# One product of constants left out ahead of each tile's scores in two 16-head attentions

## The chip, the cores and the metric

The kernel runs on one core of a Trainium2 chip. The metric is the time of one execution on the device, in microseconds (us); the median of three runs is compared.

## The reference

Four layers, each with an attention over a short context and a feed-forward part, update a residual `x` of 2 x 512 x 128 in float32. The change lies in the attentions of layers 2 and 3, which have 16 heads of 8 columns; both are the same computation, and layer 2 has a mask besides (cut):

```python
def _L2_xattn_ref(q, k, v, mask, Wq, bq, Wk, bk, Wv, bv, Wo, bo):
    B, S, D, H = (2, 256, 128, 16)
    DH = D // H
    b = q.shape[0]
    def proj(x, W, bias):
        return (x @ W + bias).reshape(b, -1, H, DH).transpose(0, 2, 1, 3)
    qh, kh, vh = (proj(q, Wq, bq), proj(k, Wk, bk), proj(v, Wv, bv))
    scores = jnp.einsum('bhqd,bhkd->bhqk', qh, kh) / math.sqrt(DH)
    scores = jnp.where(mask, -jnp.inf, scores)
    attn = jax.nn.softmax(scores, axis=-1)
    out = jnp.einsum('bhqk,bhkd->bhqd', attn, vh)
    out = out.transpose(0, 2, 1, 3).reshape(b, -1, D)
    return out @ Wo + bo

x = x + _L2_xattn_ref(_layernorm(x, axis=-1), ctx_1024, ctx_1024, mask_Bx16xSxS2_bk1, ...)
x = x + _L2_ffn_ref(_layernorm(x, axis=-1), ...)
x = x + _L3_xattn_ref(_layernorm(x, axis=-1), ctx_1024, ctx_1024, ...)
x = x + _L3_ffn_ref(_layernorm(x, axis=-1), ...)
```

`x` here is 2 x 512 x 128 and the context has 77 rows, so the scores of one batch are 16 x 512 x 77.

## The kernel before

The program is written engine by engine; each engine runs its instructions in the order of the text and waits on semaphores for the others. The residual is cut into 8 tiles of 128 rows (4 for each batch). The stages follow each other: attention 0, its feed-forward part, attention 1, its feed-forward part, the 16-head attention of layer 2 (`attention16(0, 4)`), its quantised feed-forward part, the 16-head attention of layer 3 (`attention16(1, 6)`) and the last feed-forward part.

In `attention16` TensorE (PE) first makes the queries of both batches, then the scores of tiles 0, 1 and 2, and then goes round a loop of nine steps, `t` from 0 to 8. In step `t` it does, in this order:

- for `t` up to 4: it waits until VectorE has read the scores of tile `t + 2` out of PSUM (`s16_taken`), multiplies a matrix of ones by ones into bank 0 (`keep_warm(0, 1)`, L461; its product is never read), and makes the scores of tile `t + 3` over banks 0 to 3 (`scores`, L1091: 12 matmuls, four at a time on 32 rows each). In steps 5 to 8 other work and other products of ones into bank 2 stand in this place (the two halves' output products among them);
- the averages of tile `t - 1` (`averages`, L1122 and L1126), which wait for ScalarE's copy of the turned probabilities of that tile (`p16T_ok`) and for VectorE's division of the tile before (`o16_ok`);
- the transposes of the probabilities of tile `t` (`transposes`, L1106: eight of 128 x 128, L1111: two more of 104 rows), which wait for the exponentials (`p16_ok`);
- the turning back of the averages of tile `t - 1` (`turn_back`, L1134).

The other engines, in the same loop. VectorE (DVE): for tile `t` it reads the scores out of PSUM (L1940 with the mask in layer 2, L1944 in layer 3), takes each head's maximum (L1946), and divides the averages of tile `t - 4` (L1956, L1959). GpSimd (POOL) subtracts the maximum (L696; in layer 2 a small limit before it, L694). ScalarE (ACT), in step `t`: the exponentials of tile `t` (L1489, L1491), the copy of the averages of tile `t - 2` (L1479), and the copies of the turned probabilities of tile `t - 1` (L1502, then L1506 for the 104 rows). These last copies end with the semaphore on which PE's averages of the same tile wait. The buffer of the turned probabilities is single: the next tile's copies wait for PE's averages.

`keep_warm` is a helper that is called at 21 places of the program, so all of its products have the line L461.

Of the kernel before, what the change touches and what calls it, by code (L numbers as in the profile page):

```python
# [36 lines left out]
def build(nc, a, out):  # L37
# [27 lines left out]
    with ExitStack() as ctx:  # L65
# [392 lines left out]
        def keep_warm(at, count):  # L458

            for _ in range(count):  # L460
                nc.tensor.matmul(bank[:, at, :].rearrange("p (n m) -> p n m", n=4), ones[:],  # L461
                                 ones[:].unsqueeze(1).to_broadcast([P, 4, P]), start=True, stop=True)
# [286 lines left out]
        def _(pe):  # L749
# [322 lines left out]
            def attention16(n, k):  # L1072
# [9 lines left out]
                def scores(t):  # L1082
                    b, m = t // TPB, NT * n + t
                    pe.wait_ge(q16_ok, B * n + b + 1)
                    if t:
                        pe.wait_ge(s16_taken, m)
                    for stationary, moving in ((HI, HI), (HI, LO), (LO, HI)):
                        begin, end = stationary == moving, stationary == LO
                        for g in range(4):
                            rows = slice(32 * g, 32 * (g + 1))  # L1090
                            last = nc.tensor.matmul(bank[:, g, 0:BK * NC],  # L1091
                                                    qT[stationary][rows, b, (t % TPB) * P:(t % TPB + 1) * P],
                                                    k_blocks[moving][rows, b].rearrange("p h k -> p (h k)"),
                                                    start=begin, stop=end)
                    last.then_inc(s16_in_psum, 1)

                def transposes(t):

                    m, z = NT * n + t, t % 2
                    pe.wait_ge(p16_ok, 2 * (m + 1))  # L1100
                    if t:
                        pe.wait_ge(p16T_ok, 2 * m)
                    else:
                        pe.wait_ge(q16_ok, B * (n + 1))
                    for c in range(NPAIR):
                        last = nc.tensor.transpose(bank[:, 4 + c // 4, (c % 4) * P:(c % 4 + 1) * P],  # L1106
                                                   p16[:, z, 2 * PK * c:2 * PK * (c + 1)], ident[:])
                    last.then_inc(p16T_in_psum, 1)
                    for g in range(2):
                        first = HM * PK + LP * g  # L1110
                        last = nc.tensor.transpose(bank[0:LP, 6, g * P:(g + 1) * P], p16[:, z, first:first + LP],  # L1111
                                                   ident[:])
                    last.then_inc(p16T_in_psum, 1)

                def averages(t):

                    b, m = t // TPB, NT * n + t
                    pe.wait_ge(p16T_ok, 2 * m + 2)
                    if m >= 1:
                        pe.wait_ge(o16_ok, m)  # L1120
                    for g in range(2):
                        nc.tensor.matmul(bank[:, 7, g * P:(g + 1) * P], va_left[:, n, b, g, :], p16T[0:LP, NPAIR + g, :],  # L1122
                                         start=(g == 0), stop=False, skip_group_check=True)
                    for c in range(NPAIR):
                        g, rows = c // 4, slice(VW * (c % 4), VW * (c % 4 + 1))
                        last = nc.tensor.matmul(bank[rows, 7, g * P:(g + 1) * P], va_pair[:, n, b, c, :], p16T[:, c, :],  # L1126
                                                start=False, stop=(g == 1), skip_group_check=True)
                    last.then_inc(oT16_in_psum, 1)

                def turn_back(t):  # L1130

                    pe.wait_ge(oT16_ok, NT * n + t + 1)
                    for g in range(2):
                        last = nc.tensor.transpose(bank[:, 7, (2 + g) * P:(3 + g) * P], oT16[:, g, :], ident[:])  # L1134
                    last.then_inc(o16_in_psum, 1)

                def output_transposes(b):
                    for t in range(TPB * b, TPB * (b + 1)):
                        pe.wait_ge(o16_ok, NT * n + t + 1)
                        last = nc.tensor.transpose(bank[:, b, (t % TPB) * P:(t % TPB + 1) * P], o16[:, t, :], ident[:])  # L1140
                    last.then_inc(o16T_in_psum, 1)

                def output(b):
                    pe.wait_ge(o16T_ok, B * n + b + 1)
                    result_part(b, (3, 7)[b], lambda t: q16T[:, t // TPB, (t % TPB) * P:(t % TPB + 1) * P],
                                w16[:, n, WO, :])
# [7 lines left out]
                for t in range(NT + 1):  # L1154
                    if t + 3 < NT:
                        pe.wait_ge(s16_taken, NT * n + t + 3)
                        keep_warm(0, 1)
                        scores(t + 3)
                    elif t == NT - 3:
                        pe.wait_ge(s16_taken, NT * (n + 1))  # L1160
                        keep_warm(2, 1)
                    elif t == NT - 2:
                        output_transposes(0)
                        keep_warm(2, 1)
                    elif t == NT - 1:
                        output(0)
                        keep_warm(2, 1)
                    else:
                        keep_warm(2, 2)
                    if t:  # L1170
                        averages(t - 1)
                    if t < NT:
                        transposes(t)
                    if t:
                        turn_back(t - 1)
# [48 lines left out]
            nc.tensor.matmul(bank[:, 3, 0:P], ones[:], diag_down[:], start=True, stop=True).then_inc(w2T_in_psum, 1)  # L1224
            keep_warm(5, 3)
            attention16(0, 4)
            pe.wait_ge(wq3_ok, 3)
            pe.wait_ge(o16T_ok, B)
# [24 lines left out]
            for b in range(B):  # L1253
# [6 lines left out]
                last.then_inc(res_in_psum, 1)  # L1260
            keep_warm(3, 3)
            attention16(1, 6)
            keep_warm(5, 5)
            global_max(2, 1)
# [885 lines left out]
```

## Time and profile before

| what | us |
|---|---|
| median of 3 runs | 504.54 |
| lowest and highest run | 503.65, 505.76 |
| the profiled execution | 503.58 |
| its span, first to last instruction | 501.8 |
| PE busy (share of the span) | 428.7 (85%) |
| DVE busy | 345.4 (69%) |
| ACT busy | 257.7 (51%) |
| POOL busy | 132.3 (26%) |
| PE in products of ones (L461), all places | 72.7 |
| mean granted clock of TensorE, as a share of its full clock | 0.942 |

The profile is one execution. The busy times are unions of an engine's instructions; a matmul's recorded length holds its way through the array, so that neighbours overlap, and the distance between starts is the better measure of what one costs PE. In the trace times are in us from the first instruction. The loop of the first 16-head attention stands at 306 to 344 us, that of the second at 395 to 432 us.

### The profile page before, as it was taken

The numbers are of one execution on the slowest core, as the hardware profiler recorded it, in microseconds if no ns is written. First come the engines' busy times: TensorE is split into PE (matmuls) and PEld (weight loads), VectorE is DVE, ScalarE is ACT, GpSimd is POOL, SyncE is SP. The second block draws the span as 40 slices with busy tenths as digits, with TensorE's granted clock in tenths as the row PEclk, the third lists the DMA queues.
The fourth block names the chain that finished last, engine by engine and source line by source line (L and its number), as shares of the span: only waits on it lengthen the run. The fifth ranks groups of instructions, "written<-read, shape, count | busy, mean of one in ns | idle before, by whom it ended". The sixth has DMA issues, their size and how long they took to land.

```text
span 501.8 us, 8243 instructions
## 1 busy us (share of the span) xinstructions
PE 428.7 (85%) x2814; PEld 333.9 (67%) x2814; DVE 345.4 (69%) x767; ACT 257.7 (51%) x486; POOL 132.3 (26%) x196
## 2 busy tenths in 40 slices
PE   8989999999999999889998866998628699875095
PEld 5768989999999998679996634675214367532044
DVE  5658787777777776663338878835777883567983
ACT  3667766777766775453432133663441377225811
POOL 4530042403300000320105536682223552100000
PEclk9999999999999999998999997999957799988589
DMA  7789200000000000000000000000000000000001
GB/s 225 227 153 67 9 0 2 0 0 0 0 0 0 1 1 0 1 1 1 1 0 1 0 1 1 1 2 1 0 1 0 1 1 1 1 0 1 0 0 42
DMA packets 28456, 9.38 MB, mean 19 GB/s; under 512 B 17918, under 2 KB 27915, under 8 KB 28427
## 3 DMA queue, kind: packets, MB, share of 16 engines
q1 hardware_dynamic: 27164, 8.38, 10.2%
q10 hardware_dynamic: 1263, 0.61, 0.4%
q8 instruction: 17, 0.28, 0.3%
q14 instruction: 12, 0.10, 0.1%
HBM read 8.47 MB, written 0.52 MB: 18 GB/s over the span
## 4 chain that ended last, share of the span: by engine, by line
PE 69%; DVE 18%; issue 6%; ACT 4%; POOL 2%; POOLq 0%; DVEq 0%; ACTq 0%
PE bank L461 7%; PE bank L839 6%; PE bank L466 6%; PE bank L979 6%; PE bank L468 5%; PE bank L467 5%; PE bank L828 5%; PE bank L829 5%; PE bank L1106 3%; PE bank L860 3%; PE bank L1275 2%; PE bank L1122 2%; DVE stats L1610 2%; PE bank L1126 2%; PE bank L937 2%
## 5 line engine op out<-in xcount | busy, mean ns | idle before, releaser
L461 PE MATMUL bank<-ones 128*128 128x512 f32 x132 | 72.7, 677 | 4.9 <-POOL ident L531 1.8
L1685 DVE TENSOR_TENSOR probT_lo<-bank,probT_hi 128x512 fp32r<-128x512 f32 (+1 forms) x80 | 55.1, 688 | 23.7 <-ACT probT_hi L1363 23.6
L1363 ACT ACTIVATE probT_hi<-bank 128x512 fp32r<-128x512 f32 (+1 forms) x80 | 47.5, 593 | 42.8 <-PE bank L839 42.8
L1678 DVE TENSOR_REDUCE neg_max<-bank 128x1 f32<-128x589 f32 x64 | 49.1, 768 | 17.8 <-PE bank L829 16.6
L1354 ACT ACTIVATE shared<-bank,neg_max 128x589 f32<-128x589 f32 x64 | 47.9, 749 | 4.9 <-DVE neg_max L1678 4.8
L839 PE MATMUL bank<-ident,shared 128*128 128x128 f32 (+1 forms) x320 | 48.0, 272 | 0.4 <-ACT shared L1354 0.4
L607 POOL TENSOR_TENSOR rstd<-var_eps,minus_half 128x4 f32<-128x4 f32 x14 | 14.7, 1049 | 117.2 <-DVE var_eps L1616 117.2
L461 PEld LDWEIGHTS bank<-ones 128*128 128x128 f32 x132 | 25.8, 217 | 26.0 <-issue 19.8
L839 PEld LDWEIGHTS bank<-ident,shared 128*128 128x128 f32 (+1 forms) x320 | 39.8, 142 | 2.7 <-ACT shared L1354 0.6
L1858 DVE SCALAR_TENSOR_TENSOR x_residual<-bank,gate,x_residual 128x128 f32<-128x128 f32 x64 | 17.9, 344 | 24.0 <-PE bank L979 23.9
L466 PE MATMUL bank<-probT_hi,kv_lat_hi 128*128 128x512 f32 x64 | 30.9, 483 | 1.7 <-DVE probT_lo L1685 1.7
L979 PEld LDWEIGHTS bank<-w,hT 128*128 128x128 f32 x256 | 31.3, 201 | 0.6
L979 PE MATMUL bank<-w,hT 128*128 128x128 f32 (+1 forms) x256 | 31.6, 285 | 0.0
L562 POOL CAST a_now_hi<-ab 128x128 fp32r<-128x128 f32 x8 | 2.3, 290 | 99.8 <-PE bank L468 99.8
L1444 ACT ACTIVATE hT<-bank,vec_cols 128x512 f32<-128x512 f32 x24 | 16.4, 687 | 23.5 <-PE bank L468 23.5
L696 POOL TENSOR_TENSOR scratch<-scratch,neg_max 128x1232 f32<-128x1232 f32 x11 | 24.7, 2248 | 6.5 <-DVE neg_max L1946 6.0
L1068 PE MATMUL bank<-ident,pmax 128*128 128x128 f32 x14 | 3.7, 362 | 26.0 <-DVE pmax L1715 26.0
L468 PE MATMUL bank<-probT_hi,kv_lat_lo 128*128 128x512 f32 x64 | 25.2, 394 | 0.0
L467 PE MATMUL bank<-probT_lo,kv_lat_hi 128*128 128x512 f32 x64 | 25.1, 393 | 0.0
L1502 ACT ACTIVATE w<-bank 128x1024 f32<-128x1024 f32 x16 | 16.4, 1023 | 11.5 <-PE bank L1106 11.4
L1068 PEld LDWEIGHTS bank<-ident,pmax 128*128 128x128 f32 x14 | 2.4, 222 | 29.7 <-DVE pmax L1715 29.7
L828 PE MATMUL bank<-kvT_hi,qT_hi 128*128 128x296 f32 x64 | 19.5, 305 | 1.7 <-ACT shared L1354 1.2
(360 smaller groups left out, 1108.0 us busy)
## 6 DMA issues: line engine op xcount, KB each, us to landing
shared<-in_mask_Bx16xSxS_bk SPq DMA_DIRECT2D x8, 154.0 KB, 7.8
shared<-in_L_xattn_Wkv SPq DMA_DIRECT2D x8, 128.0 KB, 3.9
w<-in_L_ffn_W SPq DMA_DIRECT2D x1, 1024.0 KB
shared<-in_L_xattn_Wq SPq DMA_DIRECT2D x4, 128.0 KB, 3.8
x_residual<-in_x ACTq DMA_DIRECT2D x2, 256.0 KB, 4.8
shared<-in_L_xattn_Wo SPq DMA_DIRECT2D x4, 128.0 KB, 4.4
out_x<-x_residual SPq DMA_DIRECT2D x1, 512.0 KB, 3.2
wn<-in_L_ffn_w_gate SPq DMA_DIRECT2D x1, 192.0 KB, 3.7
```

Of the source, the lines that this page charges most:

```text
L461: nc.tensor.matmul(bank[:, at, :].rearrange("p (n m) -> p n m", n=4), ones[:], ones[:].unsqueeze(1).to_broadcast([P, 4, P]), start=True, s ...
L466: nc.tensor.matmul(out, lhsT[HI], rhs[HI], start=first, stop=False)
L467: nc.tensor.matmul(out, lhsT[HI], rhs[LO], start=False, stop=False)
L468: return nc.tensor.matmul(out, lhsT[LO], rhs[HI], start=False, stop=last)
L828: nc.tensor.matmul(left, q[stationary], kvT[moving][:, b, 0:HALF], start=begin, stop=end)
L829: last = nc.tensor.matmul(right, q[stationary], kvT[moving][:, b, HALF:wide], start=begin, stop=end)
L839: last = nc.tensor.transpose(bank[0:n, PT_BANK[b][c], i * P:(i + 1) * P], prob[b][:, i, c * P:c * P + n], ident[:])
L979: last = nc.tensor.matmul(bank[:, 6 + b, i * P:(i + 1) * P], hT[:, side, j, b, i * P:(i + 1) * P], w2[:, bass.ds(e, 1), j, :].rearrange("p ...
L1354: nc.scalar.activation(prob[b][:, i, :], scores0(i), ACT.Exp, bias=neg_max[:, b, i:i + 1], accum_out=row_sum[:, b, i:i + 1])\
L1363: nc.scalar.activation(probT[HI][0:n, SLOT[c], :], bank[0:n, PT_BANK[b][c], :], ACT.Copy)\
L1678: nc.vector.tensor_reduce(neg_max[:, b, i:i + 1], scores0(i), AX.X, ALU.max, negate=True)\
L1685: nc.vector.tensor_tensor(probT[LO][0:n, SLOT[c], :], bank[0:n, PT_BANK[b][c], :], probT[HI][0:n, SLOT[c], :].bitcast(F32), ALU.subtract). ...
```

## The change

One line goes: the product of ones into bank 0 in steps 0 to 4 of the loop. It is executed five times in each of the two attentions. The wait ahead of it stays.

```diff
@@ attention16, TensorE's program @@
                 for t in range(NT + 1):
                     if t + 3 < NT:
                         pe.wait_ge(s16_taken, NT * n + t + 3)
-                        keep_warm(0, 1)
                         scores(t + 3)
                     elif t == NT - 3:
                         pe.wait_ge(s16_taken, NT * (n + 1))
```

PE's order in step 2 of the first attention, before (`ones` is the matrix of ones, `w` the turned probabilities, `hT` the exponentials, `xn` the copied averages):

```order
L461 MATMUL bank<-ones 128x512
L1091 MATMUL bank<-k_blocks_hi,qT_hi 128x308 x4
L1091 MATMUL bank<-k_blocks_lo,qT_hi 128x308 x4
L1091 MATMUL bank<-k_blocks_hi,qT_lo 128x308 x4
L1122 MATMUL bank<-w,va_left 128x128 x2
L1126 MATMUL bank<-w,va_pair 32x128 x8
L1106 MATMUL bank<-ident,hT 128x128 x8
L1111 MATMUL bank<-ident,hT 104x128 x2
L1134 MATMUL bank<-ident,xn 128x128 x2
```

The same step in the changed kernel:

```order
L1091 MATMUL bank<-k_blocks_hi,qT_hi 128x308 x4
L1091 MATMUL bank<-k_blocks_lo,qT_hi 128x308 x4
L1091 MATMUL bank<-k_blocks_hi,qT_lo 128x308 x4
L1122 MATMUL bank<-w,va_left 128x128 x2
L1126 MATMUL bank<-w,va_pair 32x128 x8
L1106 MATMUL bank<-ident,hT 128x128 x8
L1111 MATMUL bank<-ident,hT 104x128 x2
L1134 MATMUL bank<-ident,xn 128x128 x2
```

Ten products of ones are gone from PE's order and nothing else moved; the orders of the other engines are unchanged.

## Rows read from the trace of the kernel before

**Rows 1.** The page, chain that ended last: shares by engine and by line.

```profile
PE 69%; DVE 18%; issue 6%; ACT 4%; POOL 2%; POOLq 0%; DVEq 0%; ACTq 0%
PE bank L461 7%; PE bank L839 6%; PE bank L466 6%; PE bank L979 6%; PE bank L468 5%; PE bank L467 5%; PE bank L828 5%; PE bank L829 5%; PE bank L1106 3%; PE bank L860 3%; PE bank L1275 2%; PE bank L1122 2%; DVE stats L1610 2%; PE bank L1126 2%; PE bank L937 2%
```

**Rows 2.** The chain in order of time, step 2 (start us, us, what).

```profile
315.97 0.86 PE bank L461 x2
316.83 0.63 PE bank L1091 x12
...
320.13 0.86 PE bank L461 x2
```

**Rows 3.** Timeline, DVE and POOL in step 2 (start us, us, engine line op).

```profile
317.50 1.44 DVE L1940 SCALAR_TENSOR_TENSOR shared<-shared,bank 128x1232 f32<-128x1232 uint8 x1 [0.77 <-PE bank L1091]
...
320.61 0.29 DVE L1959 TENSOR_TENSOR shared<-bank,inv 128x128 f32<-128x128 f32 x1
...
320.83 2.25 POOL L696 TENSOR_TENSOR shared<-shared,neg_max 128x1232 f32<-128x1232 f32 x1
```

**Rows 4.** Timeline, end of step 4 and start of step 5, without scores.

```profile
325.71 0.71 PE L1122 MATMUL bank<-w,va_left 104*128 104x128 f32 x4
...
326.93 1.09 PE L1106 MATMUL bank<-ident,hT 128*128 128x128 f32 x8
...
327.86 0.38 PE L1111 MATMUL bank<-ident,hT 128*104 128x128 f32 x2
...
328.06 1.02 ACT L1502 ACTIVATE w<-bank 128x1024 f32<-128x1024 f32 x1 [0.61 <-PE bank L1106]
...
328.29 1.02 PE L461 MATMUL bank<-ones 128*128 128x512 f32 x2
...
328.98 0.38 ACT L1506 ACTIVATE w<-bank 104x256 f32<-104x256 f32 x1
...
329.40 0.52 PEld L1122 LDWEIGHTS bank<-w,va_left 104*128 104x128 f32 x4 [0.92 <-ACT w L1506]
```

**Rows 5.** Timeline, steps 0 and 1 of the first attention.

```profile
306.84 2.08 PE L461 MATMUL bank<-ones 128*128 128x512 f32 x2 [1.58 <-DVE shared L1940]
...
308.85 0.63 PE L1091 MATMUL bank<-k_blocks_hi,qT_hi 32*128 32x308 f32 x4
...
309.12 0.37 ACT L1491 ACTIVATE hT<-scratch 128x208 f32<-128x208 f32 x1
...
309.92 1.38 PE L1106 MATMUL bank<-ident,hT 128*128 128x128 f32 x8
...
313.22 0.71 PE L1122 MATMUL bank<-w,va_left 104*128 104x128 f32 x4
```

**Rows 6.** Timeline, the second attention: step 0, averages of steps 4 and 5.

```profile
395.43 2.07 PE L461 MATMUL bank<-ones 128*128 128x512 f32 x2 [1.58 <-DVE scratch L1944]
...
414.29 0.71 PE L1122 MATMUL bank<-w,va_left 104*128 104x128 f32 x4
...
417.99 0.52 PEld L1122 LDWEIGHTS bank<-w,va_left 104*128 104x128 f32 x4 [0.92 <-ACT w L1506]
```

**Rows 7.** Stretches: length, busy PE, PEld, DVE, ACT, POOL (count), granted clock, DMA.

```profile
292.00:294.00 2.00, 0.62 (x3) 0.39 (x3) 1.93 (x12) 0.00 (x0) 1.26 (x2) 1.00 0.00 0
...
304.00:306.00 2.00, 1.15 (x12) 0.80 (x12) 1.99 (x2) 0.64 (x1) 1.70 (x3) 0.50 0.04 8
...
310.00:312.00 2.00, 1.98 (x11) 1.56 (x12) 1.92 (x2) 0.67 (x1) 0.93 (x1) 0.86 0.00 0
...
446.00:448.00 2.00, 2.00 (x4) 0.67 (x3) 0.52 (x1) 0.00 (x0) 0.00 (x0) 0.73 0.00 0
```

**Rows 8.** Timeline, PE in the last feed-forward part, ahead of 447 us.

```profile
443.76 2.03 PE L937 MATMUL bank<-ident,xn 128*128 128x128 f32 x8 [1.81 <-DVE xn L2066]
445.58 1.77 PE L461 MATMUL bank<-ones 128*128 128x512 f32 x2
```

## The prediction

> **What bounds the kernel now.** I read the page's chain first: 69% of the span's end hangs on PE, and 7% on the products of ones alone [rows 1]. So this kind of work does lie on the path, though that row doesn't say at which of its places. The chain in order of time shows that it does at this one: in step 2 of the loop every piece is PE's, a product of ones takes 0.86 us of it, and the step lasts 320.13 - 315.97 = 4.16 us; without the ones PE has 320.13 - 316.83 = 3.30 us of work [rows 2]. A reader who stops here takes 0.86 us off each step. The timeline tells what comes next when PE has less to do. DVE's work for a tile runs from 317.50 to the end of its division at 320.61 + 0.29, so 3.40 us; POOL needs 2.25 us and a small one before it [rows 3]. And there is a ring through two engines: PE's averages and transposes of one tile, then ACT's two copies of what was transposed, then PE's averages of the next tile. Step 5 of the kernel before shows that ring bare, because it has no scores: PE was through with its ones (they start at 328.29 and take 0.86 of path) and waited for ACT's copy that began at 328.98; the averages could only start at 329.40, 3.70 us after those of the step before at 325.71 [rows 4]. In the second attention the same two starts are 417.99 - 414.29 = 3.70 us apart, with the same releaser [rows 6]. The last view is the granted clock: it is 0.50 (the lower level, 1.2 GHz) as the loop starts and returns to full (2.4 GHz) inside the stretch 310 to 312 [rows 7].
>
> **The change part by part.** It removes ten products of ones, five in each attention, and moves nothing. The wait on VectorE ahead of them stays, with the scores behind it in place of the ones.
>
> *Steps 2 to 4, three in each attention.* The bounds of such a step are PE's own 3.30 us below and 4.16 us, nothing gained, above. Between them stand DVE's 3.40 and the ring's 3.70. I take 3.70, as the one that the trace shows in the act. What could add to it: scores stand inside the ring's wait. From the last of the eight transposes to ACT's second copy's end there are 329.36 - 327.86 = 1.50 us (328.98 + 0.38 = 329.36) [rows 4]. In it PE has the two small transposes and the turning back, which fill 328.29 - 327.86 = 0.43 us, and scores of 0.63 [rows 2]; the sum, 1.06, leaves 0.44 us of slack. So PE starts to wait for ACT once a tile, and of the 0.86 us only 4.16 - 3.70 = 0.46 comes back. Three steps give 1.38 us for each attention.
>
> *Steps 0 and 1, at the low clock.* Before, the first ones start at 306.84, and the first averages (tile 0) at 313.22, 6.38 us later. The scores behind the ones start at 308.85, so the ones cost 2.01 us there [rows 5]. Now the scores start at 306.84 and take 309.92 - 308.85 = 1.07 us at the low clock [rows 5]. The eight transposes of tile 0 follow. Their price at the low clock has the nearest row in other transposes of the same shape, eight of them in 445.58 - 443.76 = 1.82 us [rows 8]; at the full clock they take 327.86 - 326.93 = 0.93 us, which is the lower bound [rows 4]. ACT starts its copy 0.20 us after the eighth (328.06 - 327.86) and needs 1.30 us for both; PE follows 0.04 us later [rows 4]. ACT isn't held by the exponentials of tile 1, which end at 309.12 + 0.37 = 309.49, before the copy is due at about 309.9 [rows 5]. Sum: 1.07 + 1.82 + 0.20 + 1.30 + 0.04 = 4.43 us against 6.38, a gain of 1.95. The scores of step 1 fit in ACT's 1.5 us even at 1.07, so the second product of ones, over 1 us on PE before, gives back only what isn't under that copy; it's in the sum already.
>
> *Steps 5 to 8 and all behind.* The step from 325.71 to 329.40 already has the ring's length, and nothing is changed in it [rows 4]. DVE, POOL and ACT work on tiles that arrived earlier by the same amount. The rest shifts as a block: what follows takes its input from the last tile of the attention, and no transfer from memory is awaited there.
>
> The sum: 1.95 + 1.38 = 3.33 us for the first attention. The second starts its loop at 395.43 and comes to the averages of step 4 at 414.29, 18.86 us [rows 6]; the first needs 325.71 - 306.84 = 18.87 [rows 4, 5]. So it's the same again, 6.66 us in all. Against the profiled execution's own 503.58 us that is 496.9. That execution lies 0.96 below the median of 504.54; if the offset is the execution's luck, the median to come is 497.9. I take 497.4, between them.
>
> **The clock.** The ones leave a place where PE has just sat still and the clock is low, so the return to full is the one thing that could be lost with them. In the first attention it came after ones, scores and a few transposes without a gap [rows 5, 7]. In the changed kernel PE is as gapless there: scores until 307.9, transposes until 310.2, the scores of step 1 until 311.2. But over half of it is transposes. The trace has one place that speaks to this: from 443.76 PE did eight transposes in 1.82 us and then ones, and the clock was back inside the stretch 446 to 448 [rows 7, 8]. So transposes didn't keep it low there. The Trainium skill speaks against it: "TensorE: Matmul & The Clock Gate", Part 4, says that the full clock does not engage for transposes, which don't count as busy in the same way. By that rule the loop would stay slow, which is the second rival below; this one row of the trace doesn't agree with it. That the clock, once full, falls again inside the loop is unlikely: PE pauses 0.4 us in 3.7, and in 292 to 294 it was busy for 0.62 of 2 us with the clock at 1.00 [rows 7].
>
> **The rivals.** *The whole price comes back.* If ACT and DVE gave way, PE's own 3.30 would be the step: 3 x 0.86 for steps 2 to 4, 2.01 and some 1.06 for steps 0 and 1, 5.65 us an attention, 11.3 in all, 492.3 us. For it speaks the chain, all PE; against it the wait for ACT in rows 4 and 6, in both attentions.
>
> *The clock stays low, and the kernel gets slower.* Place: steps 1 to 4, where half or more of PE's work is transposes and narrow products. Price: the scores went from 0.63 to 1.07, the transposes from 0.93 to 1.82 [rows 2, 4, 5, 8], so some 1.85 times; a step of 3.30 us becomes 6.1, past the ring, 1.9 longer than before. If it stays low until the ones of step 5, three steps lose 1.9, step 5 (2.67 of work and 0.86 of ones, at 1.85 times 6.5) loses 2.8, and the 1.95 at the start is kept: 6.6 slower in each attention, 516.8 us. It decides from the second slow step on: each costs 6.1 - 3.7 = 2.4 of a gain of 3.3. One slow step in each attention leaves 6.66 - 4.8 = 1.9, so 501.7 to 502.6 us, close to no change. If it never returned in the loop, the time would go beyond 530.
>
> *DVE becomes the bound.* Its 3.40 lies under 3.70, so this changes nothing unless its waits on PE add 0.3; if instead the ring closes faster than in step 5, DVE's 3.40 gives 6 x 0.30 = 1.8 us more gain, 495.1.
>
> **How the numbers follow.** The forecast (3.70 a step, the clock back as before) has 0.78 and gives 495.1 to 500; its upper part is for low stretches of the clock in the later stages, which begin and end at other instants in each execution. The whole price has 0.05 (492.3), one slow step or so in each attention 0.08 (501 to 505), the slow loop 0.09 (from 510 up). The range 494.0 to 502.0 leaves out the first and the last of these and part of the third. A change within 0.5% (502.0 to 507.1) is about what a measurement can't tell from none. Faster by more: 0.78 + 0.05 and 0.02 of the third, 0.85; within 0.5%: 0.06; slower: 0.09.
>
> **What would show it.** In the profile after: averages that start 3.70 us apart in steps 2 to 4 of both attentions, with PE's weight load of L1122 waiting 0.4 to 0.5 us for ACT's L1506; the first averages 4.4 us after the first scores of the loop; the granted clock back within about 6 us of the loop's start; 10 products of ones fewer (20 of the 132 rows of L461). Steps of 3.3 would prove the first rival, a clock of 0.50 through the loop and steps of 6 the second. It would be wrong if the steps were 3.7 and the time still didn't fall: then a later stage gives back what the loops gain.

## The result, and the profile after

The changed kernel takes 498.9 us (median of 20 runs, 496.65 to 505.44) against 505.76 for the kernel before, run beside it (20 runs, 503.27 to 509.06). The ratio is 0.987 with a 95% interval of 0.9847 to 0.9893: 1.3% faster, some 6.6 us. The run of 505.44, over 3 us slower than the next, counts as slow and is not in the ratio. The forecast was 497.4 us in a range of 494.0 to 502.0, and a gain of 6.66.

The profiled execution took 499.96 us with a span of 498.2, only 3.6 us under that of before; why that pair shows half the gain is told below. From its page, the busy times and the shares of the chain, which answer to [rows 1]:

```profile
PE 423.2 (85%) x2794; PEld 334.9 (67%) x2794; DVE 345.9 (69%) x767; ACT 257.9 (52%) x486; POOL 132.3 (27%) x196
...
PE 66%; DVE 19%; issue 7%; ACT 5%; POOL 2%; POOLq 0%; DVEq 0%; ACTq 0%
PE bank L839 6%; PE bank L466 6%; PE bank L979 6%; PE bank L468 5%; PE bank L467 5%; PE bank L461 5%; PE bank L828 5%; PE bank L829 5%; PE bank L1106 4%; PE bank L860 3%; PE bank L1274 2%; PE bank L1122 2%; DVE stats L1609 2%; PE bank L1126 2%; PE bank L937 2%
```

PE has 20 matmuls fewer (x2814 before), the ones on the chain went from 7% to 5%, and ACT's share rose from 4% to 5%. Lines ahead of the edit keep their numbers (the averages are L1122 in both), those behind it are one lower (ACT's copies are L1501 and L1505 now).

The chain of the changed kernel in order of time, from the start of the first loop to the averages of step 3 (start us, us, what; "issue" is time in which the engine waited for nothing that the profile shows):

```profile
309.71 1.15 PE bank L1091 x11
310.86 1.91 PE bank L1106 x8
...
312.80 0.45 ACT w L1501
313.25 0.47 issue
313.71 0.39 ACT w L1505
314.10 0.04 issue
314.14 0.71 PE bank L1122 x4
...
315.43 1.04 PE bank L1106 x8
...
316.49 0.24 ACT w L1501
316.74 0.68 issue
317.42 0.39 ACT w L1505
317.80 0.04 issue
317.84 0.71 PE bank L1122 x4
...
321.54 0.71 PE bank L1122 x4
```

Where before every piece of a step was PE's [rows 2], the chain now goes PE averages, PE transposes, ACT's two copies, PE averages. The "issue" between the copies is time in which ACT's first copy still runs. The scores are off the chain. One step is 317.84 - 314.14 = 3.70 us, the next 321.54 - 317.84 = 3.70. The first averages come 314.14 - 309.71 = 4.43 us after the loop's start, which was 6.38 before [rows 5].

The timeline of the same step, with the wait at the end of each row in brackets:

```profile
316.49 1.02 ACT L1501 ACTIVATE w<-bank 128x1024 f32<-128x1024 f32 x1 [0.61 <-PE bank L1106]
...
317.26 0.29 DVE L1958 TENSOR_TENSOR shared<-bank,inv 128x128 f32<-128x128 f32 x1
317.42 0.38 ACT L1505 ACTIVATE w<-bank 104x256 f32<-104x256 f32 x1
...
317.84 0.52 PEld L1122 LDWEIGHTS bank<-w,va_left 104*128 104x128 f32 x4 [0.57 <-ACT w L1505]
317.84 0.71 PE L1122 MATMUL bank<-w,va_left 104*128 104x128 f32 x4 [0.33 <-ACT w L1505]
```

PE waits 0.33 us for ACT's second copy, which ended at 317.42 + 0.38 = 317.80, while VectorE's division (L1958) was done at 317.26 + 0.29 = 317.55. The second loop reads the same; these are its first scores, its first averages and those of step 4:

```profile
395.06 0.63 PE L1091 MATMUL bank<-k_blocks_hi,qT_hi 32*128 32x308 f32 x4 [1.68 <-DVE scratch L1943]
...
399.49 0.71 PE L1122 MATMUL bank<-w,va_left 104*128 104x128 f32 x4
...
410.58 0.71 PE L1122 MATMUL bank<-w,va_left 104*128 104x128 f32 x4 [0.33 <-ACT w L1505]
```

399.49 - 395.06 = 4.43 again, and the loop's start to the averages of step 4 takes 410.58 - 395.06 = 15.52 us, where before it took 18.86 [rows 6]. In what follows "the loop" is this stretch, from PE's first matmul of step 0 to the averages of step 4.

Why the two profiled executions differ by 3.6 us and not by 6.6: the loop of the first attention began at 309.71, where it began at 306.84 before [rows 5], although nothing ahead of it was changed. The granted clock shows where the 2.87 us went. Stretches of the changed kernel (length, busy PE, PEld, DVE, ACT, POOL, granted clock, DMA), and behind them two of the kernel before:

```profile
286.00:288.00 2.00, 2.00 (x13) 2.00 (x13) 1.10 (x2) 0.00 (x0) 0.00 (x0) 0.62 0.00 0
296.00:298.00 2.00, 2.00 (x6) 1.02 (x6) 1.11 (x3) 0.20 (x1) 1.50 (x1) 0.68 0.00 0
298.00:300.00 2.00, 2.00 (x4) 0.68 (x3) 0.74 (x1) 0.69 (x1) 0.85 (x1) 0.50 0.00 0
...
312.00:314.00 2.00, 2.00 (x18) 1.49 (x16) 1.82 (x2) 1.48 (x5) 1.76 (x2) 0.56 0.00 0
314.00:316.00 2.00, 1.95 (x30) 1.54 (x27) 1.81 (x2) 1.71 (x4) 1.92 (x2) 1.00 0.00 0
```

```profile
286.00:288.00 2.00, 2.00 (x18) 1.93 (x18) 1.38 (x2) 0.10 (x1) 0.00 (x0) 1.00 0.00 0
...
298.00:300.00 2.00, 0.94 (x13) 0.46 (x12) 1.03 (x3) 0.69 (x1) 0.00 (x0) 1.00 0.00 0
```

In the trace of before the stretches from 286 to 290 and from 296 to 300 all have a clock of 1.00. On the chain PE's 16 matmuls at 286.15 (L1035) take 3.04 us, where before they took 1.96, and the queries behind them lose another 1.7 us. So the pair gains 2 x 3.34 in the loops and loses 2.87 ahead of them, which leaves 3.81; the other 0.2 us lie in the rest of the program. This one pair of executions would have understated the change by almost half.

### The profile page after: what moved, and what is told of

It reads as the page before. It is cut to its first block, busy times and chain, and to the rows that moved or that the text cites. A ratio compares the mean times of both kernels' runs of the same rounds, so it can differ in the third digit from the quotient of the medians.

```text
span 498.2 us, 8203 instructions
## 1 busy us (share of the span) xinstructions
PE 423.2 (85%) x2794; PEld 334.9 (67%) x2794; DVE 345.9 (69%) x767; ACT 257.9 (52%) x486; POOL 132.3 (27%) x196
## 4 chain that ended last, share of the span: by engine, by line
PE 66%; DVE 19%; issue 7%; ACT 5%; POOL 2%; POOLq 0%; DVEq 0%; ACTq 0%
PE bank L839 6%; PE bank L466 6%; PE bank L979 6%; PE bank L468 5%; PE bank L467 5%; PE bank L461 5%; PE bank L828 5%; PE bank L829 5%; PE bank L1106 4%; PE bank L860 3%; PE bank L1274 2%; PE bank L1122 2%; DVE stats L1609 2%; PE bank L1126 2%; PE bank L937 2%
## 5 line engine op out<-in xcount | busy, mean ns | idle before, releaser
L461 PE MATMUL bank<-ones 128*128 128x512 f32 x112 | 59.5, 663 | 1.8 <-POOL ident L531 1.8
L461 PEld LDWEIGHTS bank<-ones 128*128 128x128 f32 x112 | 22.3, 216 | 21.6 <-issue 19.7
L937 PE MATMUL bank<-ident,xn 128*128 128x128 f32 x56 | 14.1, 335 | 8.9 <-DVE xn L1771 4.5
```

## The experiments

The theory: in steps 2 to 4 a ring through PE's averages, PE's transposes and ACT's two copies sets 3.70 us; with one product of ones PE itself set 4.16. The main rival: PE's own work sets the step at any size of the product, so that each column more or less counts.

### A dose of ones

The product of steps 0 to 4 at half its length, and doubled:

```diff
-                        keep_warm(0, 1)
+                        nc.tensor.matmul(bank[:, 0, 0:2 * P].rearrange("p (n m) -> p n m", n=2), ones[:],
+                                         ones[:].unsqueeze(1).to_broadcast([P, 2, P]), start=True, stop=True)
```

> Products of ones of half the length (256 columns) stand in steps 0 to 4, in place of the full ones of before and of none in the changed kernel. Theory (a ring through ACT sets the step): steps 2 to 4 last 3.70 to 3.80 us, since the 0.43 us of ones fall into PE's wait for ACT (0.33 us in the changed kernel); rival (PE's own work sets the step): 3.70 + 0.43 = 4.13. By the theory the first averages come 5.4 to 6.0 us after the loop's start (4.43 in the changed kernel, and about 1 us of ones at the low clock), and the loop's start to the averages of step 4 lasts 16.6 to 17.4 us (15.53 in the changed kernel, 18.87 before).

```diff
-                        keep_warm(0, 1)
+                        keep_warm(0, 2)
```

> Two products of ones in each of steps 0 to 4. Theory (with one product PE is already the bound, with none the ring through ACT is): steps 2 to 4 go from 4.16 to 4.16 + 0.86 = 5.02 us, so that the series of none, half, one and two products reads 3.70, about 3.75, 4.16, 5.02: flat first, then the full price. Rival (the products only keep the clock, and PE's time is not what bounds a step): 4.2 to 4.5 us.

The chain in order of time, one step with half a product (it is L1157 there), then one step with two:

```profile
315.00 0.43 PE bank L1157 x2
315.43 0.63 PE bank L1091 x12
316.06 0.64 PE bank L1122 x4
...
318.74 0.43 PE bank L1157 x2
```

```profile
323.80 1.72 PE bank L461 x4
325.52 0.62 PE bank L1091 x10
...
328.82 1.72 PE bank L461 x4
```

Steps 2 to 4 took 3.74 us with half a product (318.74 - 315.00) and 5.02 with two (328.82 - 323.80). With none, half, one and two the series is 3.70, 3.74, 4.16 and 5.02. The first 0.43 us of ones costs 0.04, the next 0.43 costs 0.42, and a further 0.86 costs 0.86: flat until PE's work reaches the ring, then the full price. PE's own work of 3.30 and 0.43 is 3.73, so with half a product the two limits are level, and the chain there is all PE again. The rival's 4.13 is out. The loops took 16.61 and 17.54 us with half a product; the second lies 0.14 over the upper expectation: there the clock came back 6.1 us after its start, in the first loop after 3.7. The four kernels of this section and the next ran once each, beside one run of the kernel before; their whole times (500.10, 521.37, 504.04 and 502.79 us, beside 504.26) are not read here, since their first loops began anywhere from 306.86 to 312.71 us.

### Step 0 and steps 1 to 4 apart

```diff
-                        keep_warm(0, 1)
+                        if t:
+                            keep_warm(0, 1)
```

> The product of ones is left out in step 0 alone and stays in steps 1 to 4. Theory: steps 2 to 4 stay at 4.16 us; the first averages come 5.5 to 6.0 us after the loop's start (6.38 before), because the product of step 1, at the low clock, now stands under and behind ACT's copy; loop's start to the averages of step 4 18.0 to 18.5 us. Rival (the parts add up, and step 0 alone gives back its 1.95): 16.9.

```diff
-                        keep_warm(0, 1)
+                        if t == 0:
+                            keep_warm(0, 1)
```

> The product of ones stays in step 0 alone and is left out in steps 1 to 4. Theory: steps 2 to 4 last 3.70 us; the first averages come 5.8 to 6.4 us after the loop's start; loop's start to the averages of step 4 16.9 to 17.5 us, so that step 0 left out alone and steps 1 to 4 left out alone give less together than the whole change (3.34). On the clock: by the theory it returns to full in this kernel no earlier after the loop's start than in the changed one by more than chance; by the rival (ones bring it back sooner than transposes) it is back 2 us or more earlier after the loop's start than in the changed kernel (4.06 us there).

Without the ones of step 0 alone the loops took 17.72 and 17.69 us, a gain of 1.2 and a little more than expected (18.0 at best), with the first averages after 5.23 and 5.19 (5.5 at best expected): the clock came back while the ones of step 1 ran, and they took 1.3 us, not 2. With the ones in step 0 alone they took 17.10 and 17.52, a gain of 1.3 to 1.8. Steps 2 to 4 were 4.16 and 3.70 as the theory has it. Together the halves give 2.5 to 2.9, less than the 3.34 of the whole. The difference lies in the ones of step 1: once those of step 0 are gone, they cost 0.8 us up to the first averages (5.2 against 4.43); with those of step 0 in place they cost 0.36 in the first attention (6.38 against 6.02) and nothing in the second (6.37 against 6.43, with the clock back later).

On the clock the second kernel tells against its rival. It returned 4.07 and 5.33 us after the loop's start with ones in step 0, and 4.0 to 4.1 us after it in all six loops of the changed kernel that were traced (3.7 and 3.9 in the kernel before). Ones ahead of the scores didn't bring it back 2 us sooner anywhere; 0.4 us is the most.

### The changed kernel again

> The changed kernel once more, unaltered. Theory: loop's start to the averages of step 4 15.5 us in both attentions, steps 2 to 4 at 3.70; if the clock returns later in this execution the first averages alone come later, the steps stay at 3.70 once it is full. The stages ahead of the loop are the same code as before, so where the loop begins differs by the clock alone (306.8 us in the one trace of before, 309.7 in the one of the change). Ratio to before 0.985 to 0.990.

Ratio 0.9873 (0.9835 to 0.9912). Both loops took 15.52 us, with steps of 3.70. The first began at 311.72, later still; in this trace the clock was at half from 203.1 to 213.3 us, in the first feed-forward part, where both traces above had it full. A third set ran beside the attempts to better it that come below:

> The changed kernel once more, unaltered, beside the two that try to better it on the same chip: loop's start to the averages of step 4 15.6 us, steps of 3.70, ratio to before 0.985 to 0.990.

Ratio 0.9893 (0.984 to 0.9945), and loops of 15.53 that began at 307.46 and 392.78. Six loops in three executions agree within 0.01 us, while their start in the program moves by 4.3.

### The ring cut

```diff
-                            .then_inc(p16T_ok, 1)
-                        act.wait_ge(p16T_in_psum, 2 * m + 2)
-                        nc.scalar.activation(p16T[0:LP, NPAIR:NPAIR + 2, :],
-                                             bank[0:LP, 6, 0:2 * P].rearrange("p (c q) -> p c q", c=2), ACT.Copy)\
-                            .then_inc(p16T_ok, 1)
+                            .then_inc(p16T_ok, 2)
```

> The changed kernel without ACT's second copy of the turned probabilities (L1505 there, 104 x 256; the last 13 of the 77 context rows then enter the averages with stale values, which this leaves out on purpose of timing). The averages wait for the first copy alone. Theory (the ring PE averages, PE transposes, ACT's two copies sets the 3.70 us): the ring shrinks by what the second copy adds, to 1.22 + 0.93 + 0.20 + 1.02 + 0.05 = 3.42, level with DVE's own 3.40, so steps 2 to 4 last 3.40 to 3.50 us, and step 5 too is shorter than 3.70. Rival (another wait, DVE's division or the scores, sets it): 3.70.

The chain of one of its steps in order of time:

```profile
318.92 1.03 ACT w L1501
319.95 0.09 issue
320.04 0.68 PE bank L1122 x4
320.72 0.57 PE bank L1126 x16
321.29 1.04 PE bank L1106 x8
...
322.40 1.03 ACT w L1501
```

Steps 3, 4 and 5 took 3.48 us in both loops (322.40 - 318.92), against 3.70 with the copy; the ring is what it was, less a member. The expectation's 3.42 is missed by 0.06 only. Step 2 was longer, 3.67 and 3.51; in the first loop PE waited there 0.30 us for VectorE's division of the first tile, so VectorE is the next in line, as [rows 3] with its 3.40 suggested.

### The ring shortened, with the whole result

The first eight matmuls of the averages need ACT's first copy alone. Here they go ahead of the two that need the second, and each group waits for its own copy:

```diff
-                    pe.wait_ge(p16T_ok, 2 * m + 2)
+                    pe.wait_ge(p16T_ok, 2 * m + 1)
                     if m >= 1:
                         pe.wait_ge(o16_ok, m)
-                    for g in range(2):
-                        nc.tensor.matmul(bank[:, 7, g * P:(g + 1) * P], va_left[:, n, b, g, :], p16T[0:LP, NPAIR + g, :],
-                                         start=(g == 0), stop=False, skip_group_check=True)
                     for c in range(NPAIR):
                         g, rows = c // 4, slice(VW * (c % 4), VW * (c % 4 + 1))
-                        last = nc.tensor.matmul(bank[rows, 7, g * P:(g + 1) * P], va_pair[:, n, b, c, :], p16T[:, c, :],
-                                                start=False, stop=(g == 1), skip_group_check=True)
+                        nc.tensor.matmul(bank[rows, 7, g * P:(g + 1) * P], va_pair[:, n, b, c, :], p16T[:, c, :],
+                                         start=(g == 0), stop=False, skip_group_check=True)
+                    pe.wait_ge(p16T_ok, 2 * m + 2)
+                    for g in range(2):
+                        last = nc.tensor.matmul(bank[:, 7, g * P:(g + 1) * P], va_left[:, n, b, g, :],
+                                                p16T[0:LP, NPAIR + g, :], start=False, stop=(g == 1),
+                                                skip_group_check=True)
```

> The changed kernel with the averages in the other order: first the eight matmuls that need ACT's first copy alone, behind a wait for that copy, then the two that need the second copy, behind a wait for it; the whole result is computed. Theory: the second copy passes under the first matmuls, the ring is 3.42 us, steps 2 to 5 last 3.40 to 3.55 us, and each attention is 0.9 to 1.2 us shorter: ratio to before 0.981 to 0.986, some 2 us under the changed kernel. Rival (the ring isn't the bound): steps of 3.70 and the changed kernel's ratio of 0.987.

Steps 3 to 5 took 3.37, 3.46 and 3.39 us in both loops, step 2 3.56 and 3.67 (3.55 at most expected), and the loops 14.54 and 14.97, 0.55 to 1.0 shorter than the changed kernel's. The chain of its step 4 shows who took over:

```profile
320.70 1.45 DVE scratch L1941
...
322.20 1.32 issue
323.52 0.26 DVE inv L1957
...
323.80 0.30 DVE shared L1960
324.11 0.14 issue
324.24 0.65 PE bank L1123 x16
```

The averages (L1123) now wait for VectorE's division of the tile before, at the end of its row of work for a tile. The time: ratio 0.9841 (0.98 to 0.9882) against 0.9893 (0.984 to 0.9945) for the changed kernel run beside it. The loops are shorter beyond doubt; the whole times overlap, and whether this kernel beats the changed one can't be told from these runs.

### The clock held with ones elsewhere

Behind the scores of tiles 0, 1 and 2 PE waits 1.7 to 2.4 us for VectorE in the changed kernel, and there or just behind the clock was at half in every loop of the traces above. Ones in those waits, one product or two:

```diff
                 for t in range(3):
                     scores(t)
+                    keep_warm(4, 1)
```

> The changed kernel, and one product of ones (into bank 4) behind the scores of each of tiles 0, 1 and 2, where PE waits 2 us for VectorE. It takes 0.86 of that wait at the full clock and 1.7 at half. Theory: the waits of PE there let the clock fall to half, and with it scores and transposes of steps 0 and 1 cost 1.07 and 1.8 us; with ones in the waits the clock is still full as the loop starts, the first averages come 3.1 us after it, not 4.4, and 1.3 us an attention is gained, 2.6 in all: 496.3 where the changed kernel has 498.9. Rival (one product is too little to hold the clock): 4.4 us and 498.9 as without them.

> As the kernel with one product of ones behind each of the scores of tiles 0 to 2, but with two each. Theory: 1.72 us still fits in PE's wait of 2.2 us at the full clock, so the clock is held in both attentions, the first averages come 3.1 us after the loop's start: 496.3. Rival (the ones delay the next scores): where the clock is at half as they begin, two take 3.4 us and push each next scores back by 1.7, up to 5 us an attention: 500 or more.

The clock was held in three of the four loops, and fell back in the first loop with one product at 306.6 to return at 310.0. The loop of the second attention with one product, in stretches, and then the timeline at its step 2:

```profile
392.00:394.00 2.00, 0.95 (x2) 0.13 (x3) 1.97 (x3) 1.34 (x2) 1.43 (x2) 1.00 0.00 0
394.00:396.00 2.00, 1.94 (x22) 1.52 (x22) 2.00 (x2) 1.12 (x2) 1.43 (x2) 1.00 0.04 8
396.00:398.00 2.00, 1.17 (x16) 0.99 (x16) 1.97 (x2) 1.71 (x4) 1.67 (x1) 1.00 0.00 0
```

```profile
397.46 0.71 PE L1122 MATMUL bank<-w,va_left 104*128 104x128 f32 x4
...
401.18 0.29 DVE L1959 TENSOR_TENSOR shared<-bank,inv 128x128 f32<-128x128 f32 x1
...
401.61 0.57 PE L1122 MATMUL bank<-w,va_left 104*128 104x128 f32 x3 [0.78 <-DVE shared L1959]
```

At the full clock the first averages came 397.46 - 394.01 = 3.45 us after the loop's start, 0.98 earlier than in the changed kernel, but the next waited 0.78 us for VectorE's division, 4.15 us in all. In the first attention the first averages came after 3.61 and 3.80 us. The loops took 14.77 to 14.97, so 0.55 to 0.75 us of the expected 1.3 stayed. What failed in the expectation is that PE alone was counted. The ratios were 0.9874 (0.9828 to 0.992) and 0.9878 (0.9826 to 0.9929), beside 0.9873 for the changed kernel: no difference that can be told. The delay of the scores that the rival feared did not show with two products, whose clock was full there; with one, where the clock fell, the loop's scores began 3.00 us after those of tile 2, where it is 2.81 in the changed kernel, and a loop counted from its own start leaves that out.

The same with more ones in two waits ahead of the first 16-head attention, where the clock had fallen in the first trace of the change:

```diff
             keys_values(1)
-            keep_warm(3, 2)
+            keep_warm(3, 4)
...
-            keep_warm(5, 3)
+            keep_warm(5, 5)
             attention16(0, 4)
...
                     scores(t)
+                    keep_warm(4, 1)
```

> As the kernel with one product of ones behind the scores of tiles 0 to 2, and two more products each in the two waits for the layer norms ahead of the first 16-head attention (4 in place of 2, 5 in place of 3), where the trace of the change fell to half clock at 286.5 and 296.7 us and began its loop 2.9 us later than the trace of before. Theory (the clock's falls in these waits are what moves the loop's start): the loop starts at 307 us or earlier, the clock stays at full from 270 to 320, median 495 to 496.5. Rival (the ones delay the transposes behind them): loop's start at 308 to 311 and a median no better than that of the kernel with ones behind the scores alone.

The clock did stay full from 233.8 to 356.7 us in this trace, and yet the loop began at 311.35, and the median was 501.34 (ratio 0.9878, 0.9825 to 0.9932). The delay came from further ahead. The loop began 311.35 - 306.84 = 4.51 us later than in the trace of before. Of this 2.64 were there as the chain reached the transposes of the first feed-forward part (L937 at 206.02, before 203.38), and 4.46 at the next ones of that part (214.37, before 209.91), with the clock at half from 206.5 to 213.3. The added ones stand behind both places and delayed the loop by next to nothing, so the rival's cause isn't what moved it either. So the theory that the two waits move the loop's start is wrong as the main cause, though they did move it in the profiled pair. In the second loop the ones did not hold the clock here: it was at half from 394.2 to 401.0, and that loop took 15.52, like the changed kernel's.

Both ideas together. The expectation takes it that one product held the clock in both loops; as told above, it fell in the first:

> The kernel with the pairs first, and one product of ones behind the scores of each of tiles 0, 1 and 2, which held the clock in both loops where it was tried. Theory: the averages of step 2 come 7.7 us after the loop's start at the earliest, since VectorE's division of tile 0 stands behind its work on tiles 3 and 4 (7.69 us in the kernel with ones behind the scores), so that of the 1.4 us by which the first averages could come earlier little is left: loop's start to the averages of step 4 14.4 to 14.7 us, against 14.7 to 15.0 with the pairs first alone and 15.6 in the changed kernel. Ratio to before 0.980 to 0.986.

The loops took 14.38 and 14.43 us, the shortest of all, and the ratio was 0.9857 (0.9806 to 0.9908), not apart from that of the pairs alone. In the traces each of the two is a gain of half a microsecond to one; in the whole time neither stands out of the spread.

## Why the prediction was right

**Steps 2 to 4.** Taken at 3.70 from the ring in rows 4; measured 3.70 in all of them. The series of doses and the two kernels with a shorter ring show the cause, which the prediction could only read off step 5 of each attention: PE sets the step with a whole product, the ring without one. The slack was put at 0.44 us and PE's wait is 0.33: the scores start 0.31 us behind the turning back (316.82 - 316.51), where the ones of the kernel before started 0.22 behind it; no row shows why. The sign was put on the weight load (0.4 to 0.5), and that waits longer than PE, 0.57. VectorE's 3.40, the third rival, set no step of the changed kernel: its division was done 0.25 us ahead of ACT's copy, and it set a step only in kernels that were altered further: the two with the shorter ring, and those with ones behind the scores.

**Steps 0 and 1.** Summed to 4.43; measured 4.43. That it fits to the hundredth is luck, since two small errors cancel: the eight transposes took 312.55 - 310.79 = 1.76 us to the next pair (forecast 1.82, from other transposes of that shape), and ACT started 0.25 us after them, not 0.20.

**All behind as a block.** From the averages of step 5 to those of step 8 it is 12.31 us in the traces of before and after alike, and the way from the first loop's last averages to the second loop's start 53.7 and 53.8.

**The clock.** The stake of the slower rival. In the changed kernel PE had only scores and transposes from 309.71, no ones, and the clock was full again at the end of the stretch 312 to 314. So transposes did not keep it low, in this loop or in the five others. Nor did they run at half speed once it was full: the eight of step 1 took 316.29 - 315.36 = 0.93 us, against 1.76 in step 0. The Trainium skill's statement in "TensorE: Matmul & The Clock Gate", Part 4, that the full clock does not engage for transposes is not borne out by these six loops, though scores stood among the transposes in each.

**The whole price.** The first rival's 492.3 us needed steps of 3.30; the wait of 0.33 us for ACT in every step rules it out.

**The sum and the number.** 6.66 us were forecast; the loops give 2 x 3.34 = 6.68, the medians 6.86, the ratio 6.6. The number of 497.4 is 1.5 under the median because of what it was taken from: the kernel before has a median of 505.76 over 20 runs, where three runs gave 504.54 and the profiled one 503.58. From 505.76 the same gain leads to 499.1.

## What to carry to other kernels

Here a product that only fills PE's time gave back its full price down to the next limit and nothing below it. To find that limit, look for a step of the same loop in which the work ahead of it is missing, since it shows the limit bare. When PE waits for the last of two copies, order its work so that what needs the first copy goes first. Where a clock moves the stages by several microseconds between executions, compare a stage with itself from its own start; a pair of whole executions can hide half of a gain.

## What was not expected of the hardware

The code ahead of the first loop is the same in ten of the fourteen traces taken here, and still that loop began in these ten between 306.84 and 312.71 us. The stretches at half clock lie in other places in each execution: the trace of before had one of 3.4 us (225.2 to 228.6) ahead of 300 us, that of the repeated change two, 203.1 to 213.3 and 227.0 to 233.8. In the stretch from 203 us the chain reached the transposes behind the second batch's first products (L937) at 212.86 us in the latter, where before had them at 209.91: 3 us from one stretch. Whole times spread over nearly 6 us in either kernel (503.27 to 509.06, and 496.65 to 502.33 without the slowest run), wider than what any of the refinements above gains; that the clock makes all of this spread isn't shown. What decides whether the clock falls in a given wait of PE stays open: the same code fell in one execution and not in the next.
